# Four chained graph layers on one core: the low half of each graph's last block made after VectorE's degree product and sum

## The chip, the cores and the metric

The kernel runs on one core of a Trainium2 chip. A core has five engines that run their own instruction streams and meet only at semaphores: TensorE (PE, matrix products), VectorE (DVE), ScalarE (ACT), GpSimd (POOL) and SyncE (SP, which here only issues DMAs). The metric is the device time of one execution in microseconds, the median of several runs; lower is better.

## What is computed

There are 8 graphs of 2048 nodes with 64 features. Each graph has a dense fp32 adjacency matrix (2048 x 2048, 16 MB), so the whole input is 128 MB, and it is read three times. Four layers follow one another, each closed by a residual and a layer norm. The one that matters here is the first:

```python
Ws = 0.5 * (W + jnp.swapaxes(W, -1, -2))
A = jax.nn.sigmoid(U @ U.T)
K = Ws * A[None, :, :]
deg = jnp.maximum(K.sum(axis=-1), EPS)
d = jax.lax.rsqrt(deg)
K = K * d[:, :, None] * d[:, None, :]
return w_scale * jnp.einsum('bnm,bmc->bnc', K, x)
```

`W` is the adjacency matrix. Layer 1 multiplies the adjacency matrix with three hidden states, layer 2 multiplies its transpose with a projected state, layer 3 multiplies it once more and ends in statistics over all graphs.

## The kernel before

**Tiling.** A graph is cut into 16 stripes of 128 rows (`T` = 16, number `i`), and a stripe into 4 blocks of 512 columns (`Q` = 4, number `q`). For each block (a "unit") PE transposes four 128 x 128 tiles of the column strip into the PSUM tensor `turn` and multiplies the factors of U into `uu`. ACT copies `turn` into the fp16 tensor `at` (the high half, L814) and makes the gate, the sigmoid of `uu` (L817). DVE adds the row strip and the transposed block (the sum is the slot `k`, in the tensor `pair`, L1040), and makes the low half of the block in `at`: `turn` minus the high half, in fp16 (L1041). Then `k` is multiplied by the gate: by POOL for even `q` (L1473), where ACT adds up the rows afterwards (L823), by DVE for odd `q` (L1046), where the row sums come out with the product. High and low halves of the whole graph stay on the chip; layers 1 and 3 multiply with both, so the low half of a block isn't needed until after the whole first layer.

**Degrees.** When a stripe's four blocks are multiplied, DVE sums the four partial sums (`degree`: L1054, L1056), POOL raises the result to the power -1/2 (`d`, L1482) and scales the stripe's features with it (`v`, L1486), and PE multiplies `v` with the stripe's `k` blocks (L461). For stripe `i`, `degree` runs inside stripe `i + 1`, behind its first unit; the last stripe of a graph has none behind it, so its `degree` follows its last unit directly.

**Order.** Each engine's program is written out by hand and kept in order; nothing schedules it. On DVE, `layers_0_to_2` runs stripes 0 and 1, a loop over the pairs 1 to 7 of stripes (`dve.Fori(1, TP)`, `TP` = 8), `degree` of the last stripe, the scaled degrees `wd` (L1292), the centring of the features, and the norm of layer 0 (`norm(b, 0)`: L1085, L1101 and on). Graph 0 is written out once; graphs 1 to 7 are one loop around it (`dve.Fori(1, B)`, its branch has L1351). At the end of each graph PE finishes the layer-3 projection of the graph before (L488 into `acc`), multiplies the last `v` (L461), waits for `at_lo[3]`, the semaphore that the low half of block 3 raises, and projects layer 0 (`project_halves(0, ...)`, L488 into `side`). Ten filling products follow (L607), and then the first products of layer 1 with `at` (`x_pairs`, L563), which wait for the normed features (`x_lo`).

The waits of the graph's end, in PE's program:

```python
for q in range(KP):
    k_pair(n + T - 1, 1, q, last=True)
pe.wait_ge(at_lo[3], (b + 1) * T + OPEN)
project_halves(0, b, fold)
fill(acc[:, 0, :], 10)
```

Of the kernel before, what the change touches and what calls it, by code (L numbers as in the profile page):

```python
# [27 lines left out]
ALU = mybir.AluOpType  # L28
# [5 lines left out]
T = N // P  # L34
TP = T // 2
# [3 lines left out]
Q = N // W  # L39
# [11 lines left out]
def build(nc, x_in, adj, mask_in, ut, wscale, w0, w1, w2, wout, l2w, l3w, b0, b1, b2, bout, l2b, l3b,  # L51
          gamma, beta, ident_in, fold_in, pick_in, out):
    ctx = ExitStack()
    with ctx:
# [6 lines left out]
        def sems(name, n):  # L61
            return [sem(f"{name}{i}") for i in range(n)]
# [60 lines left out]
        turn, uu = side[:, :, 0, :], side[:, :, 1, :]  # L123
# [14 lines left out]
        at_lo = sems("at_lo", Q)  # L138
# [98 lines left out]
        def tiles(ap, h):  # L237
            return half(ap, h).rearrange("p (t c) -> p t c", c=C)

        def spread(ap, h):  # L240

            return ap[:, h * HALF:(h + 1) * HALF].unsqueeze(2).broadcast_to([P, HALF, C])
# [5 lines left out]
        def at_q(part_, i, q):  # L248

            return at[:, part_, bass.ds(i, 1), q * W:(q + 1) * W].rearrange("p a w -> p (a w)")  # L250
# [47 lines left out]
        def row_slot(s):  # L298

            return ht[:, :] if s else row_ring[:, :, :].rearrange("p q w -> p (q w)")  # L300
# [726 lines left out]

        @block.vector
        def _(dve):
            def unit(b, jj, s, q, first=False):  # L1030

                i = jj * 2 + s
                n = b * T + i
                dve.wait_ge(row_in[s * KP + q // 2], (b * TP + jj + 1) * 16)
                dve.wait_ge(at_hi[q], n + 1)
                if first and q == 0:
                    dve.wait_ge(l2_used, b * T - 1 + s + OPEN_L2)
                dve.wait_ge(k_used[q % KP], n - 1 + OPEN_K)
                k = k_slot[:, s, q * W:(q + 1) * W]
                nc.vector.tensor_tensor(k, row_slot(s)[:, q * W:(q + 1) * W], turn[:, q % 2, :], ALU.add).then_inc(row_used[q], 1)  # L1040
                nc.vector.tensor_tensor(at_q(1, i, q), turn[:, q % 2, :], at_q(0, i, q), ALU.subtract)\  # L1041
                  .then_inc(at_lo[q], 1)
                if q % 2:
                    dve.wait_ge(row_used[q], n + 1 + OPEN)
                    dve.wait_ge(gated[q], n + 1 + OPEN)
                    nc.vector.scalar_tensor_tensor(k, k, 1.0, gate[:, 1, :], ALU.mult, ALU.mult,  # L1046
                                                   accum_out=part[:, s, q:q + 1]).then_inc(k_done[q], 1)

            def degree(n, s):

                for q in (1, 3):
                    dve.wait_ge(k_done[q], n + 1 + OPEN)
                dve.wait_ge(k_summed, (n + 1) * 2)
                nc.vector.tensor_reduce(deg[:, s, 0:1], part[:, s, :], AX.X, ALU.add).then_inc(deg_sum, 1)  # L1054
                dve.wait_ge(deg_sum, n + 1)
                nc.vector.tensor_scalar(deg[:, s, 1:2], deg[:, s, 0:1], 0.5, DEG_EPS, ALU.mult, ALU.max)\  # L1056
                  .then_inc(deg_done, 1)
# [8 lines left out]
            def mean_x(b):  # L1066

                dve.wait_ge(x_in_done, (b + 1) * 16)
                nc.vector.tensor_reduce(mean[:, :], x0[:, :].rearrange("p (t c) -> p t c", c=C), AX.X, ALU.add)\
                  .then_inc(cent_sum, 1)  # L1070
                dve.wait_ge(cent_sum, b + 1)
                nc.vector.tensor_scalar(mean[:, :], mean[:, :], -1.0 / C, None, ALU.mult).then_inc(cent_mean, 1)
# [155 lines left out]
            def message(b, k, m):  # L1228
                n = (b * 2 + k - 1) * Q + m
                dve.wait_ge(msg_mm, n + 1)  # L1230
                nc.vector.tensor_tensor(rows[:, m % 2, :].rearrange("p (t h) -> p t h", h=H),  # L1231
                                        turn[:, m % 2, :].rearrange("p (t h) -> p t h", h=H),
                                        over_tiles(bias[:, k - 1, :], TQ, H), ALU.add).then_inc(msg_f, 1)
                dve.wait_ge(msg_f, n + 1)
                dve.wait_ge(msg_hi, n + 1)
                c = ORDERS[k][m]
                cols = slice(c * W, (c + 1) * W)
                nc.vector.tensor_tensor(pair[:, k - 1, 1, cols], rows[:, m % 2, :], pair[:, k - 1, 0, cols],
                                        ALU.subtract).then_inc(msg_lo, 1)

            def stripe(b, jj, s, first=False, start=False):

                unit(b, jj, s, 0, first=first)
                if not start:
                    degree(b * T + jj * 2 + s - 1, 1 - s)
                for q in range(1, Q):
                    unit(b, jj, s, q)

            def y_sums(b):

# [17 lines left out]
            def finish_weights():  # L1268


                for w in (wouts[:, :], l2ws[:, :], cbias[:, 0, :], cbias[:, 1, :]):
                    u_next(nc.vector.tensor_reduce(csum[:, 0:1], w, AX.X, ALU.add))
                    u_next(nc.vector.tensor_scalar(csum[:, 1:2], csum[:, 0:1], -1.0 / C, None, ALU.mult))
                    u_next(nc.vector.tensor_scalar(w, w, csum[:, 1:2], None, ALU.add))

                u_next(nc.vector.tensor_reduce(count[:, :], mask[:, :].rearrange("p (b t) -> p b t", t=T), AX.X, ALU.add))
                u_next(nc.vector.tensor_scalar(over[:, :], count[:, :], 1.0, None, ALU.max))
                u_next(nc.vector.reciprocal(over[:, :], over[:, :]))
                assert u[0] == U_STEPS

            def layers_0_to_2(b, with_stats=False):
                for s in range(2):
                    stripe(b, 0, s, first=True, start=(s == 0))
                mean_x(b)
                with dve.Fori(1, TP) as jj:
                    for s in range(2):
                        stripe(b, jj, s)
                degree((b + 1) * T - 1, 1)
                if type(b) is int and b == 0:
                    finish_weights()  # L1290
                dve.wait_ge(v_done, (b + 1) * T)
                nc.vector.tensor_scalar(wd[:, :], d[:, :], wsc[:, :], 0.5, ALU.mult, ALU.mult).then_inc(wd_done, 1)  # L1292
                dve.wait_ge(wd_done, b + 1)
                dve.wait_ge(cent_mean, b + 1)
                for h in range(2):
                    ins = nc.vector.tensor_tensor(tiles(x0, h), tiles(x0, h), spread(mean, h), ALU.add)
                ins.then_inc(cent_x, 1)
                norm(b, 0)
                if with_stats:
                    y_norm(b - 1)  # L1300
                for c in range(Q):
                    message(b, 1, c)
                if with_stats:
                    y_sums(b - 1)
                for c in range(Q):
                    message(b, 2, c)
                if with_stats:
                    y_squares(b - 1)
                norm(b, 1)
                norm_2(b)  # L1310

            def y_norm(b):
                for h in range(2):
                    dve.wait_ge(y_proj, b * 2 + 2)
                    if h == 0:
                        dve.wait_ge(y_out, (b + 2) * 16)
                    nc.vector.tensor_tensor(tiles(y, h), natural(3, h), over_tiles(cbias[:, 2, :], HALF, C),
                                            ALU.add).then_inc(y_bias, 1)
                for h in range(2):
                    r = rstd[:, 0, h * HALF:(h + 1) * HALF]  # L1320
                    dve.wait_ge(y_sq, b * 2 + h + 1)
                    nc.vector.tensor_reduce(r, tiles(tmp, h), AX.X, ALU.add).then_inc(y_var, 1)
                    dve.wait_ge(y_var, b * 2 + h + 1)
                    nc.vector.tensor_scalar(r, r, NORM_FLOOR ** 2, None, ALU.max).then_inc(y_floor, 1)
                for h in range(2):
                    dve.wait_ge(y_rstd, b * 2 + h + 1)
                    nc.vector.tensor_tensor(tiles(y, h), tiles(y, h), spread(rstd[:, 1, :], h), ALU.mult)\
                      .then_inc(y_done, 1)
# [19 lines left out]
            u_next(nc.vector.tensor_tensor(w0s[:, :], w0s[:, :], w0row, ALU.subtract))  # L1348

            layers_0_to_2(0)  # L1350
            with dve.Fori(1, B) as b:  # L1351
                layers_0_to_2(b, True)
# [251 lines left out]
```

## Time and profile before

| | |
|---|---|
| median of 3 runs | 2364.73 us (2364.33 to 2364.92) |
| profiled execution, its own time | 2365.29 us |
| its span, first to last instruction | 2363.5 us |
| mean granted TensorE clock | 0.991 |
| PE busy | 2179.8 us (92%) |
| DVE busy | 1267.9 us (54%) |
| ACT busy | 989.4 us (42%) |
| POOL busy | 593.4 us (25%) |
| DMA | 430.41 MB, mean 182 GB/s |

A graph takes about 280 us: some 110 us for the stripes of layer 0 (beside layer 3 of the graph before), which ends with the last stripe's degrees, and some 165 us for the rest. In the rows "idle before, releaser" in square brackets is how long the engine had waited and for what; "issue" means that it waited for nothing that the profile names. Durations of neighbouring DVE instructions overlap by some 0.08 us in the rows, as the next one starts before the last one's result is written.

### The profile page before, as it was taken

To read this page: it belongs to the slowest core of one execution; us is meant where nothing else is said; L and a number is where in the kernel's file an instruction comes from. 1 tells how busy PE (TensorE), PEld (TensorE's weight loads), DVE (VectorE), ACT (ScalarE), POOL (GpSimd) and SP (SyncE) were. 2 spreads that over 40 slices of the span, in tenths; PEclk is the share of its full clock that TensorE was granted. 3 is DMA by queue.
4 is the path that set the end of the run, shared out by engine and by line. 5 is a ranking of instruction groups with operands and counts; after the bars stand their busy time and mean duration, and the time that the engine had idled before them with its cause. 6 is when DMAs were issued, how large, how long until landed. Compare 5 with 4: busy or idle time off the path is not lost.

```text
span 2363.5 us, 41907 instructions
## 1 busy us (share of the span) xinstructions
PE 2179.8 (92%) x13007; PEld 1032.3 (44%) x13105; DVE 1267.9 (54%) x2653; ACT 989.4 (42%) x2097; POOL 593.4 (25%) x588
## 2 busy tenths in 40 slices
PE   4889999998999989899898999999898998999986
PEld 2344344453445434454444534444344543445454
DVE  7951199422982159721795119932398116962157
ACT  5831078212771048510683107820376104841036
POOL 2510045200532024400342004420144102530014
PEclk9999999999999999999999999999999999999998
DMA  8920688018970289414991178801896039931531
GB/s 239 325 100 18 232 285 284 36 45 297 300 240 27 107 290 307 151 45 174 296 308 59 45 262 279 288 24 61 303 301 201 27 118 312 306 119 45 213 144 72
DMA packets 337730, 430.41 MB, mean 182 GB/s; under 512 B 17234, under 2 KB 280404, under 8 KB 323156
## 3 DMA queue, kind: packets, MB, share of 16 engines
q1 hardware_dynamic: 335056, 419.79, 53.2%
q10 hardware_dynamic: 2564, 8.92, 1.1%
q8 instruction: 98, 1.61, 0.3%
q14 instruction: 12, 0.10, 0.0%
HBM read 416.58 MB, written 12.06 MB: 181 GB/s over the span
## 4 chain that ended last, share of the span: by engine, by line
PE 74%; DVE 9%; DMA 6%; issue 5%; ACT 3%; POOL 1%; ACTq 0%; POOLq 0%; DVEq 0%; SPq 0%
PE acc L563 12%; PE side L450 10%; PE acc L518 9%; PE acc L519 9%; PE acc L520 9%; PE acc L461 8%; PE acc L581 6%; DMA ht<-adj 3%; DMA col_ring<-adj 3%; PE side L508 2%; PE side L453 2%; DVE at L1041 2%; PE side L468 1%; ACT gate L817 1%; PE acc L488 1%
## 5 line engine op out<-in xcount | busy, mean ns | idle before, releaser
L1473 POOL TENSOR_TENSOR pair<-pair,gate 128x512 f32<-128x512 f32 x256 | 326.3, 1275 | 595.5 <-DVE pair L1040 568.5
L450 PE MATMUL side<-ident,col_ring 128*128 128x128 f32 x2048 | 336.2, 287 | 94.1 <-DVE at L1041 52.6
L563 PE MATMUL acc<-at,xs 128*64 128x512 f16 x3072 | 381.3, 388 | 25.9 <-DVE xs L1145 15.9
L518 PE MATMUL acc<-at,pair 128*128 128x512 f16 (+1 forms) x1024 | 388.4, 379 | 0.0
L519 PE MATMUL acc<-at,pair 128*128 128x512 f16 (+1 forms) x1024 | 388.1, 379 | 0.0
L520 PE MATMUL acc<-at,pair 128*128 128x512 f16 (+1 forms) x1024 | 388.1, 379 | 0.0
L450 PEld LDWEIGHTS side<-ident,col_ring 128*128 128x128 f32 x2048 | 216.6, 142 | 376.1 <-issue 243.5
L814 ACT ACTIVATE at<-side 128x512 f32 (+1 forms) x512 | 306.0, 598 | 170.7 <-PE side L450 162.2
L1041 DVE TENSOR_TENSOR at<-side,at 128x512 f32 (+1 forms) x512 | 349.3, 682 | 0.0
L817 ACT ACTIVATE gate<-side 128x512 f32<-128x512 f32 x512 | 305.1, 596 | 0.1
L461 PE MATMUL acc<-pair,v 128*64 128x512 f32 x1024 | 273.6, 618 | 13.2 <-POOL v L1486 7.1
L887 ACT ACTIVATE ht<-acc 128x512 f32<-128x512 f32 x64 | 38.2, 597 | 559.3 <-PE acc L520 559.3
L563 PEld LDWEIGHTS acc<-at,xs 128*64 128x64 f16 x3072 | 159.1, 111 | 211.0 <-issue 75.7
L1231 DVE TENSOR_TENSOR rows<-side,bias 128x512 f32<-128x512 f32 x64 | 44.1, 688 | 368.3 <-PE side L508 368.3
L1510 POOL TENSOR_TENSOR xs<-x,cbias 128x1024 f32<-128x1024 f32 x8 | 18.9, 2365 | 763.1 <-DVE x L1133 763.1
L1092 DVE TENSOR_TENSOR rows<-side,mask 128x512 f32<-128x512 f32 x16 | 11.1, 691 | 350.0 <-PE side L468 350.0
L1040 DVE TENSOR_TENSOR pair<-ht,side 128x512 f32<-128x512 f32 x256 | 175.3, 685 | 21.4 <-ACT at L814 16.2
L1040 DVE TENSOR_TENSOR pair<-row_ring,side 128x512 f32<-128x512 f32 x256 | 175.3, 685 | 20.6 <-ACT at L814 13.5
L1046 DVE SCALAR_TENSOR_TENSOR pair<-pair,gate 128x512 f32<-128x512 f32 x256 | 174.6, 682 | 0.0
L823 ACT ACTIVATE pair<-pair 128x512 f32<-128x512 f32 x256 | 161.9, 633 | 2.7 <-POOL pair L1473 2.2
L518 PEld LDWEIGHTS acc<-at,pair 128*128 128x128 f16 (+1 forms) x1024 | 100.7, 98 | 134.6 <-issue 22.3
L453 PE MATMUL side<-ur,ul 128*128 128x512 bf16 x414 | 158.6, 383 | 0.0
(182 smaller groups left out, 2169.4 us busy)
## 6 DMA issues: line engine op xcount, KB each, us to landing
col_ring<-adj SPq DMA_DIRECT2D x512, 256.0 KB, 4.8
row_ring<-adj SPq DMA_DIRECT2D x128, 512.0 KB, 5.4
ht<-adj SPq DMA_DIRECT2D x128, 512.0 KB, 5.4
pair<-adj SPq DMA_DIRECT2D x40, 1024.0 KB, 6.9
row_ring<-adj SPq DMA_DIRECT2D x32, 1024.0 KB, 4.8
col_ring<-adj SPq DMA_DIRECT2D x24, 1024.0 KB, 6.7
ht<-adj SPq DMA_DIRECT2D x16, 1024.0 KB, 7.1
xs<-adj SPq DMA_DIRECT2D x16, 512.0 KB, 4.5
```

The costliest lines, as they stand in the source:

```text
L450: mm = nc.tensor.transpose(turn[:, q % 2, t * P:(t + 1) * P], col_ring[:, q, t, :], ident[:, :])
L453: nc.tensor.matmul(uu[:, q % 2, :], ul[:, bass.ds(i * P, P)], ur[:, q * W:(q + 1) * W], start=True, stop=True).then_inc(uu_done[q], 1)
L461: mm = nc.tensor.matmul(acc[g * C:(g + 1) * C, q, :], v[:, s, :], k_slot[:, s, c:c + W], start=first, stop=last)
L518: nc.tensor.matmul(out_c, hi, at_q(0, j, c), start=start, stop=False)
L519: nc.tensor.matmul(out_c, hi, at_q(1, j, c), start=False, stop=False)
L520: return nc.tensor.matmul(out_c, lo, at_q(0, j, c), start=False, stop=stop)
L563: mm = nc.tensor.matmul(acc[g * C:(g + 1) * C, home, :], xs[:, i, part_ * C:(part_ + 1) * C], at[:, h, i, c:c + W], start=(first and n == ...
L814: nc.scalar.activation(at_q(0, i, q), turn[:, q % 2, :], ACT.Copy).then_inc(at_hi[q], 1)
L817: nc.scalar.activation(gate[:, q % 2, :], uu[:, q % 2, :], ACT.Sigmoid).then_inc(gated[q], 1)
L1040: nc.vector.tensor_tensor(k, row_slot(s)[:, q * W:(q + 1) * W], turn[:, q % 2, :], ALU.add).then_inc(row_used[q], 1)
L1041: nc.vector.tensor_tensor(at_q(1, i, q), turn[:, q % 2, :], at_q(0, i, q), ALU.subtract)\
L1473: nc.gpsimd.tensor_tensor(k, k, gate[:, 0, :], ALU.mult).then_inc(k_done[q], 1)
```

## The change

In all stripes but one per graph nothing moves. In the last unit (`q` = 3) of a graph's last stripe, the low half is left out of `unit` and made behind `degree`. To tell that stripe from the others, DVE's loop over pairs ends one pair earlier and the last pair is written out behind it, in graph 0 and inside the loop over graphs. No other engine's program changes.

```diff
-            def unit(b, jj, s, q, first=False):
+            def unit(b, jj, s, q, first=False, final=False):
 ...
-                nc.vector.tensor_tensor(at_q(1, i, q), turn[:, q % 2, :], at_q(0, i, q), ALU.subtract)\
-                  .then_inc(at_lo[q], 1)
+                if not final:
+                    split(n, i, q)
 ...
+            def split(n, i, q):
+
+                nc.vector.tensor_tensor(at_q(1, i, q), turn[:, q % 2, :], at_q(0, i, q), ALU.subtract)\
+                  .then_inc(at_lo[q], 1)
 ...
                 for q in range(1, Q):
-                    unit(b, jj, s, q)
+                    unit(b, jj, s, q, final=(final and q == Q - 1))
 ...
-                with dve.Fori(1, TP) as jj:
+                with dve.Fori(1, TP - 1) as jj:
                     for s in range(2):
                         stripe(b, jj, s)
+                for s in range(2):
+                    stripe(b, TP - 1, s, final=(s == 1))
                 degree((b + 1) * T - 1, 1)
+                split((b + 1) * T - 1, T - 1, Q - 1)
```

VectorE's program at the end of a graph (1 to 7), before. `pair` is `k`, `at` the low half (L1041), L1046 the product, L1054 and L1056 `degree`, L1285 the end of the loop over pairs, L1292 `wd`; in brackets stand the semaphores waited for:

```order
L1040 TENSOR_TENSOR pair<-ht,side 128x512 [waits k_used1,at_hi3,row_in3]
L1041 ISA
L1041 TENSOR_TENSOR at<-side,at 128x512
L1046 SCALAR_TENSOR_TENSOR pair,part<-pair,gate 128x512 [waits gated3,row_used3]
L1285 REGISTER_ALU
L1285 COMPARE_AND_BRANCH
L1052 REGISTER_ALU
L1053 REGISTER_ALU [waits k_done3,k_done1]
L1054 TENSOR_REDUCE deg<-part 128x1 [waits k_summed]
L1056 TENSOR_SCALAR deg<-deg 128x1 [waits deg_sum]
L1292 TENSOR_SCALAR wd<-d,wsc 128x16 [waits v_done]
```

The same place after. The low half now has L1051, `degree` L1059 and L1061, `wd` L1300:

```order
L1040 TENSOR_TENSOR pair<-ht,side 128x512 [waits k_used1,at_hi3,row_in3]
L1046 SCALAR_TENSOR_TENSOR pair,part<-pair,gate 128x512 [waits gated3,row_used3]
L1057 REGISTER_ALU
L1058 REGISTER_ALU [waits k_done3,k_done1]
L1059 TENSOR_REDUCE deg<-part 128x1 [waits k_summed]
L1061 TENSOR_SCALAR deg<-deg 128x1 [waits deg_sum]
L1051 TENSOR_TENSOR at<-side,at 128x512
L1300 TENSOR_SCALAR wd<-d,wsc 128x16 [waits v_done]
```

The low half stood between the sum and the product, and stands between `degree` and `wd`. The product, which waits for the sum (`row_used3`), is now directly behind it.

TensorE's program at the same place (unchanged): the last `v` products, then the projection that waits for the low half:

```order
L461 MATMUL acc<-pair,v 64x512 [waits v_done]
L461 MATMUL acc<-pair,v 64x512
L488 MATMUL side<-fold,ht 128x64 [waits evac,at_lo3]
L488 MATMUL side<-fold,ht 128x64 x7
```

VectorE's program where the loop over pairs ends, after. The rows behind the branch are the first of the pair that is written out; before, `degree` and `wd` followed there:

```order
L1046 SCALAR_TENSOR_TENSOR pair,part<-pair,gate 128x512 [waits gated3,row_used3]
L1290 REGISTER_ALU
L1290 COMPARE_AND_BRANCH
L1034 ISA
L1035 REGISTER_ALU [waits row_in0]
L1040 TENSOR_TENSOR pair<-row_ring,side 128x512 [waits k_used0,at_hi0]
L1051 TENSOR_TENSOR at<-side,at 128x512
```

With it the code between the two ends of DVE's loop over graphs grows from 216 to 246 rows of this listing.

## Rows read from the trace of the kernel before

**Rows 1.** The page: the chain that ended last, by engine.
```profile
PE 74%; DVE 9%; DMA 6%; issue 5%; ACT 3%; POOL 1%; ACTq 0%; POOLq 0%; DVEq 0%; SPq 0%
```

**Rows 2.** Timeline, graph 7's end: start, duration (us), engine, line, operation, [idle, releaser].
```profile
2086.80 0.62 ACT L817 ACTIVATE gate<-side 128x512 f32<-128x512 f32 x1
2087.02 0.69 DVE L1040 TENSOR_TENSOR pair<-ht,side 128x512 f32<-128x512 f32 x1 [0.27 <-issue]
...
2087.63 0.68 DVE L1041 TENSOR_TENSOR at<-side,at 128x512 f32 x1
...
2088.23 0.68 DVE L1046 SCALAR_TENSOR_TENSOR pair<-pair,gate 128x512 f32<-128x512 f32 x1
...
2089.11 0.16 DVE L1054 TENSOR_REDUCE deg<-part 128x1 f32<-128x4 f32 x1 [0.20 <-DVE pair L1046]
2089.31 0.15 DVE L1056 TENSOR_SCALAR deg<-deg 128x1 f32<-128x1 f32 x1
2089.54 0.55 POOL L1482 TENSOR_TENSOR d<-deg,half_neg 128x1 f32<-128x1 f32 x1 [2.02 <-DVE deg L1056]
...
2090.17 0.29 POOL L1486 TENSOR_TENSOR v<-y,d 128x64 f32<-128x64 f32 x1
...
2090.51 1.94 PE L461 MATMUL acc<-pair,v 128*64 128x512 f32 x8 [0.78 <-POOL v L1486]
...
2093.54 0.42 DVE L1085 TENSOR_TENSOR rows<-side,wd 128x256 f32<-128x256 f32 x1 [1.48 <-PE side L488]
2094.00 0.43 DVE L1101 TENSOR_TENSOR rows<-rows,y 128x256 f32<-128x256 f32 x1
```

**Rows 3.** Timeline, graph 4's end: the sum, ACT's row sums, the last products.
```profile
1250.08 0.69 DVE L1040 TENSOR_TENSOR pair<-ht,side 128x512 f32<-128x512 f32 x1
...
1251.44 0.19 ACT L823 ACTIVATION_READ_ACCUMULATOR pair<-pair 128x1 f32 x1
...
1253.57 1.94 PE L461 MATMUL acc<-pair,v 128*64 128x512 f32 x8 [0.46 <-POOL v L1486]
```

**Rows 4.** Timeline, graph 0's end, where other work follows `degree` on DVE.
```profile
131.62 0.19 ACT L823 ACTIVATION_READ_ACCUMULATOR pair<-pair 128x1 f32 x1
...
132.18 0.16 DVE L1054 TENSOR_REDUCE deg<-part 128x1 f32<-128x4 f32 x1
...
136.13 0.23 DVE L1292 TENSOR_SCALAR wd<-d,wsc 128x16 f32<-128x16 f32 x1
...
138.25 0.42 DVE L1085 TENSOR_TENSOR rows<-side,wd 128x256 f32<-128x256 f32 x1 [0.56 <-PE side L488]
```

**Rows 5.** All `v` (count, min/median/max ns); timeline of graph 7, `v` beside a product.
```profile
L1486 POOL TENSOR_TENSOR v<-y,d x128: 292/294/807, 35.3 to 2090.2; 128x64 f32 x112, 128x64 f32<-128x64 f32 x16
...
2084.86 0.68 DVE L1046 SCALAR_TENSOR_TENSOR pair<-pair,gate 128x512 f32<-128x512 f32 x1
2084.90 0.80 POOL L1486 TENSOR_TENSOR v<-y,d 128x64 f32 x1 [0.18 <-POOL d L1482]
```

**Rows 6.** Stretches: span, length, busy time of each engine, granted clock (PEclk), DMA.
```profile
424.40:427.80 3.40, 3.40 (x18) 1.48 (x16) 2.81 (x9) 0.42 (x2) 0.00 (x0) 0.50 0.00 0
```

**Rows 7.** Timeline: `wd` and ACT's first relu of layer 1, graphs 1 and 3.
```profile
415.50 0.23 DVE L1292 TENSOR_SCALAR wd<-d,wsc 128x16 f32<-128x16 f32 x1 [1.04 <-POOL v L1486]
...
442.27 1.09 ACT L887 ACTIVATE ht<-side 128x512 f32<-128x512 f32 x2 [3.08 <-PE side L497]
...
974.04 0.23 DVE L1292 TENSOR_SCALAR wd<-d,wsc 128x16 f32<-128x16 f32 x1 [1.03 <-POOL v L1486]
...
999.68 1.08 ACT L887 ACTIVATE ht<-side 128x512 f32<-128x512 f32 x2 [3.08 <-PE side L497]
```

**Rows 8.** The page: a queue, a transfer's landing; timeline where graph 2 begins on PE.
```profile
q14 instruction: 12, 0.10, 0.0%
...
col_ring<-adj SPq DMA_DIRECT2D x512, 256.0 KB, 4.8
...
586.26 0.63 PE L450 MATMUL side<-ident,col_ring 128*128 128x128 f32 x4 [0.71 <-DVE at L1041]
```

More of the change, by code:

```diff
@@ L1239, in message, with stripe @@
                                         ALU.subtract).then_inc(msg_lo, 1)
-            def stripe(b, jj, s, first=False, start=False):
+            def stripe(b, jj, s, first=False, start=False, final=False):
                 unit(b, jj, s, 0, first=first)
```

## The prediction, as put on record before the changed kernel was run

> **What bounds the kernel now.** I read the page first. PE is busy for most of the span, and the chain that ended last lies on PE for 74% and on DVE for 9% [rows 1]. So the time is PE's work plus the places at which PE waits, and the end of a graph is one of these. I then took the timeline there. The reader should follow one chain in it [rows 2]: DVE's last sum (2087.02, 0.69 us), the low half (2087.63), the product (2088.23, 0.68), the sum of the degrees (2089.11) and its scaling (2089.31), POOL's power (2089.54) and `v` (2090.17), and then PE's last products at 2090.51, which had waited for `v` for 0.78 us. From there it goes on without slack: PE's projection ends the 1.48 us wait of DVE's L1085 at 2093.54, and the norm that follows releases the first products of layer 1. Nothing else arrives late in this stretch, so what is cut from the chain ahead of `v` is cut from the kernel, up to the 0.78 us that PE waits there. The low half is part of the chain by its place alone: the product doesn't read it.
>
> **The change, part by part.** I work with graph 7 and then ask of each other graph whether it is different.
>
> Taken out ahead of the product: the low half. Back to back, the sum and the low half start 2087.63 - 2087.02 = 0.61 us apart, and the low half and the product 2088.23 - 2087.63 = 0.60 us; so the product starts 1.21 us behind the sum.
>
> Added: a wait that was covered. The product reads what the sum has written and waits for `row_used3`. Before, the low half lay between them; now the sum must have ended, and its semaphore must have come. The end is at 2087.02 + 0.69 = 2087.71. The trace has no sum with a product straight behind it, so I bound the gap by two dependent pairs on DVE: L1085 ends at 2093.96 and L1101 starts at 2094.00, a gap of 0.04 us; the product ends at 2088.91 and the sum of degrees follows after 0.20 us [rows 2]. The second pair has the reading of the accumulator and two register steps with their own waits in between, the first is a tensor operation behind a tensor operation, which is what we have here. I take 0.04 and keep 0.20 as the other end. The product then starts at 2087.75 instead of 2088.23: 0.48 us earlier (0.32 with the other gap).
>
> Other things that the product and the degree wait for: the gate of block 3 is ready at 2086.80 + 0.62 = 2087.42, ahead of 2087.75. `degree` also waits for ACT's row sums of block 2. They are tightest in graph 4 [rows 3]: ACT ends at 1251.44 + 0.19 = 1251.63; by the sum above DVE arrives at 1250.08 + 0.69 + 0.04 + 0.68 + 0.20 = 1251.69. It just fits. The register steps between product and degree stay, so I keep their 0.20.
>
> The low half in its new place costs DVE its 0.6 us behind the scaling of the degree: it starts some 0.2 us behind the start of L1056, so at 2088.83 + 0.2 = 2089.0 in new times, and ends at about 2089.7. `wd` has to wait for POOL's `v`, in new times until 2089.69 + 0.29 = 2089.98, and DVE was idle for 1.03 us there before. So it is hidden under POOL's power and `v`, with 0.3 us to spare, and costs nothing. If POOL were faster by that much it would start to cost. PE's projection waits for `at_lo3`, too, but only behind its last `v` products, so about 2 us after the low half is done. In PE's program only that projection stands behind the wait. No queue of SP, ACT or POOL is passed.
>
> POOL beside the low half: POOL's power and `v` ran beside an idle DVE and now run beside the low half. An operation of DVE can hold POOL up: `v` takes 0.80 us where it starts beside a product (19 of the 128 take 0.40 to 0.81), against a median of 0.29 [rows 5]. Beside the low half it never does: going through the timeline, 81 of the 128 overlap with L1041 and with no other operation of DVE, and all 81 took 0.29 us. I take nothing for it; its upper bound is 0.5 us a graph.
>
> PE's side: it can only use what it waits. That is 0.78 us in graph 7, and in five of the seven graphs of the loop it is 0.73 or more; in graph 4 [rows 3] and in graph 6 it is 0.46, because PE reaches the place later. So five graphs gain 0.48, two gain 0.46.
>
> Graph 0 is different [rows 4]. Its row sums end at 131.81, so `degree` can start at 131.85 at the earliest (with the same 0.04 us for a semaphore), 0.33 us before 132.18. And behind `degree` DVE has 3.6 us of work on the weights before `wd`, so there the low half is not hidden: `wd` moves from 136.13 to 136.13 - 0.33 + 0.6 = 136.4, the centring behind it ends (1.6 us later) at about 138.05, against L1085 at 138.25 before, which PE released. I take 0.2 us for graph 0.
>
> The written-out pair: the same instructions with constants for addresses, so it has fewer register steps; DVE waits for ACT in it (0.27 us at 2087.02), so this brings nothing. The code grows, see the rivals.
>
> The sum: 5 x 0.48 + 2 x 0.46 + 0.2 = 3.5 us; with the gap of 0.20 it is 7 x 0.32 + 0.1 = 2.3 us. The profiled execution took 2365.29 us (span 2363.5), so it would take 2361.8; it is 0.56 above the median of the runs, 2364.73, and the median goes to 2361.2.
>
> **What is late next** is the same chain, 0.48 us shorter. PE still waits 0.3 us for `v` in five graphs and about nothing in graphs 4 and 6.
>
> **The rivals.**
>
> *The clock decides over more than the change.* In graph 1 there is a stretch of 3.4 us at the start of layer 1's products with a granted clock of 0.50, so 1.2 instead of 2.4 GHz [rows 6]. Before it PE had waited 2.06 us for the norm. The stretch costs time: from `wd` to the first relu it is 442.27 - 415.50 = 26.77 us in graph 1, and 999.68 - 974.04 = 25.64 in graph 3, which has none [rows 7]: 1.13 us. Graphs 1, 2 and 6 have it, graphs 3, 4, 5 and 7 don't, although all seven wait the same 2.06 us. What differs is only when in the run the wait falls. The change moves these moments by 0.7 us in graph 1 to 3.5 in graph 7, so the pattern will be drawn anew. Two stretches fewer give 3.5 + 2.3 = 5.8 us, 2358.9; two more give 1.2 us, 2363.5; four more (all seven graphs) -1.0, 2365.7. For: the trace shows both outcomes with the same wait. Against a large effect: the runs before lie within 0.6 us, less than one stretch. I see no reason for fewer or for more, so it widens the range and doesn't move the middle.
>
> *A wait takes the low half's place.* If the product can't close up to the sum, or POOL loses 0.5 us beside the low half, or PE isn't there earlier, the gain shrinks to between 0 and 2.3 us: 2362.4 to 2364.7. Against: the rows above. For: in graphs 4 and 6 three engines arrive within 0.1 us of each other.
>
> *Slower: VectorE's code.* The loop over graphs grows on DVE from 216 to 246 rows of the program. So far its code stays in reach once it has been run: the instruction queue beside PE's moved 12 packets in the whole run, 0.10 MB, too few for a reload at each of six returns [rows 8]. If the longer loop no longer stays, each return waits for a transfer, and it waits at a bad place: where a graph begins, PE waits for DVE's first low half (0.71 us at 586.26) [rows 8]. the trace shows no wait for code, so the price is bounded by nothing below and above by what a transfer takes from issue to landing, 4.8 us for a column block [rows 8]. Half of that, 2.4 us at six returns, is 14.4 us, less the 3.5: 2375.6; the upper end is 2390. It decides the sign from 0.6 us a return, and passes +0.2% from 1.4 us.
> The Trainium skill ("Runtime: NRT & Kernel Launch", section "Instruction fetch mechanics") says that most engines hold 512 instructions in two blocks of 256, and that a taken branch out of these must fetch its target first. By that rule a loop of 216 or of 246 rows and its waits stays if it touches two blocks only, and the longer one is the likelier to touch a third; then the time is the 2375.6 above. That 12 packets sufficed agrees with the rule for the loop before; for the longer one nothing here shows it yet.
>
> *The change does nothing*, as the low half was hidden already: the rows speak against it, since DVE isn't idle between sum and product.
>
> **How the numbers follow.** Gain as worked out, with at most one clock stretch more or fewer: 0.55, and it gives 2360.1 to 2362.3; the predicted time is 2361.2. Two or more stretches fewer: 0.12 (2358.9 and below). Two or more stretches more: 0.13 (2363.5 and above). A new wait: 0.13 (2362.4 to 2364.7). Slower by code: 0.07 (above 2373 for most of it). The range of 2358.8 to 2365.0 leaves out the last, half of the second and a part of the third, 0.18 in all. 0.2%, about what a measurement of this kernel can tell from no change, is 4.7 us: faster means below 2360.0. The sum of 3.5 lies inside; with one stretch fewer it is 4.6, just inside too, with two it is out. So faster 0.17, same 0.77, slower 0.06.
>
> **What would show it.** In the trace after: from the last sum's start to the product's start 0.73 us instead of 1.21 (0.89 with the long gap); from that sum to `v` products of PE 3.0 instead of 3.49; the low half next to POOL's power, DVE's idle time before `wd` cut from 1.03 to about 0.3; `v` at 0.29; L1085's wait of 1.48 unchanged; the number of half-speed stretches counted and priced at 1.13 each; the instruction queue still near 12 packets, and PE's wait at the start of a graph near 0.7. The prediction is wrong if the product starts later than 0.9 us behind the sum, if `v` takes 0.8, if packets on that queue rise to dozens, or if the gain per graph is there and the median doesn't move with it, once the stretches are counted.

## The result, and the profile after

The changed kernel takes 2386.88 us (median of 5 runs, 2386.0 to 2391.21) against 2364.73 us before (5 runs, 2362.53 to 2367.64). The ratio is 1.0099 with a 95% interval of 1.0087 to 1.0111: 22 us slower. The forecast was 2361.2, the range 2358.8 to 2365.0. The profiled execution has a span of 2389.1 us against 2363.5, so the traces show 25.6 us to be explained (the table below adds up to it).

The place that was changed first: the timeline of the changed kernel at the end of graph 7 (start, duration in us, engine, line; L1051 is the low half, L1059 and L1061 `degree`, L1494 `v`), to be laid beside [rows 2].

```profile
2111.04 0.69 DVE L1040 TENSOR_TENSOR pair<-ht,side 128x512 f32<-128x512 f32 x1
...
2111.77 0.69 DVE L1046 SCALAR_TENSOR_TENSOR pair<-pair,gate 128x512 f32<-128x512 f32 x1
...
2112.66 0.16 DVE L1059 TENSOR_REDUCE deg<-part 128x1 f32<-128x4 f32 x1 [0.20 <-ACT pair L823]
2112.85 0.15 DVE L1061 TENSOR_SCALAR deg<-deg 128x1 f32<-128x1 f32 x1
2112.93 0.68 DVE L1051 TENSOR_TENSOR at<-side,at 128x512 f16<-128x512 f32 x1
2113.09 0.55 POOL L1490 TENSOR_TENSOR d<-deg,half_neg 128x1 f32<-128x1 f32 x1 [1.37 <-DVE deg L1061]
2113.72 0.29 POOL L1494 TENSOR_TENSOR v<-y,d 128x64 f32<-128x64 f32 x1
...
2114.04 0.23 DVE L1300 TENSOR_SCALAR wd<-d,wsc 128x16 f32<-128x16 f32 x1 [0.43 <-POOL v L1494]
2114.06 1.51 PE L461 MATMUL acc<-pair,v 128*64 128x512 f32 x6 [0.19 <-POOL v L1494]
```

The product starts 0.73 us behind the sum (before 1.21), PE's last products 3.02 us (before 3.49), `v` takes 0.29 us, and the low half ends at 2113.61, ahead of `v` at 2114.01. Here everything went as intended, and in all seven graphs of the loop: from the sum to `wd` it was 3.47 us in each, and is 3.00.

The loss is where a graph begins. The same view of the changed kernel around 866 us, the start of graph 3. L1217 is the last operation of a pass of DVE's loop over graphs, L1040 the first of the next:

```profile
865.36 0.96 DVE L1217 TENSOR_TENSOR xs<-x,xs 128x768 f16<-128x768 f32 x1 [0.91 <-ACT xs L962]
...
869.25 0.69 DVE L1040 TENSOR_TENSOR pair<-row_ring,side 128x512 f32<-128x512 f32 x1 [2.92 <-issue]
...
870.68 1.09 PE L450 MATMUL side<-ident,col_ring 128*128 128x128 f32 x4 [3.75 <-DVE at L1051]
...
871.90 0.60 ACT L814 ACTIVATE at<-side 128x512 f32 x1 [4.34 <-PE side L450]
```

The same two operations in the kernel before:

```profile
862.73 0.96 DVE L1212 TENSOR_TENSOR xs<-x,xs 128x768 f16<-128x768 f32 x1 [0.91 <-ACT xs L962]
863.65 0.69 DVE L1040 TENSOR_TENSOR pair<-row_ring,side 128x512 f32<-128x512 f32 x1
```

Between them 0.92 us had passed and now 3.89 pass. DVE waits 2.92 us for nothing that the profile names ("issue"), PE waits 3.75 us for DVE's low half, and ACT 4.34 us for PE. The page of the changed kernel has the cause in one line (queue, packets, MB), against 12 packets in [rows 8]:

```profile
q14 instruction: 43, 0.35, 0.0%
```

31 packets more, 5 for each of the 6 returns to the head of the loop and one over. The queue is VectorE's: only VectorE's program was changed, and TensorE's queue (q8) moved 98 packets in both kernels. The packets also fall where DVE waits. In the stretch from 866 to 870 us, which holds the wait above, the changed kernel has two of them:

```profile
q14 instruction: 2, 0.02, 1.0%
```

The other three of this pass come at 880, 983 and 1146 us. The kernel before has no packet on this queue from 504 to 2316 us, through all six returns.

The groups of DVE's sums by what ended the idle time, changed kernel and then before:

```profile
L1040 DVE TENSOR_TENSOR pair<-row_ring,side 128x512 f32<-128x512 f32 x256 | 175.6, 686 | 46.3 <-issue 28.7 <-ACT at L814 14.8 <-PE acc L461 0.7
```

```profile
L1040 DVE TENSOR_TENSOR pair<-row_ring,side 128x512 f32<-128x512 f32 x256 | 175.3, 685 | 20.6 <-ACT at L814 13.5 <-issue 4.7 <-PE acc L461 0.2
```

The 25.6 us, from start times in the two timelines (after minus before):

| part of the program | us |
|---|---|
| last sum to `wd`, graphs 1 to 7 (3.47 to 3.00 each) | -3.3 |
| last operation of a graph to the next one's first sum, six returns (5.54 to 23.39 in all) | +17.9 |
| stripes of graphs 2 to 7, which follow these | +4.5 |
| `wd` to the first relu, graphs 1 to 7 (three with a half-speed stretch before, six now) | +3.4 |
| up to graph 0's `wd` (136.13 to 138.57) | +2.4 |
| graph 0, `wd` to the first relu (25.89 to 24.70) | -1.2 |
| start of graph 1 (0.88 to 2.67), and its stripes (-0.9) | +0.9 |
| first relu to the last norm's end, all graphs | -0.6 |
| from graph 7's last norm to the end | +1.6 |

The fourth line is TensorE's clock (three stretches more at 1.13 us each), and there are stretches in a new place, too. Stretches of the changed kernel at a graph's beginning and behind a graph's end (span, length, busy time of each engine, then the granted clock, 0.50 in both, and DMA):

```profile
870.50:873.90 3.40, 3.22 (x13) 1.57 (x14) 3.12 (x7) 1.70 (x4) 1.32 (x2) 0.50 0.18 56
990.00:993.40 3.40, 3.40 (x20) 1.46 (x18) 2.37 (x9) 0.87 (x2) 0.00 (x0) 0.50 0.00 0
```

The first one begins at the end of PE's wait of 3.75 us at a return: 1.2 GHz at a place where the kernel before had 2.4 in all graphs. Five of the six returns have one. What they cost is part of the third line of the table, which also holds a scatter of 1 to 2 us a graph.

### The profile page after: what moved, and what is told of

Its sections match the earlier page's. It is cut to its first block, busy times and chain, and to the rows that moved or that the text cites. A ratio compares the mean times of both kernels' runs of the same rounds, so it can differ in the third digit from the quotient of the medians.

```text
span 2389.1 us, 41814 instructions
## 1 busy us (share of the span) xinstructions
PE 2195.6 (92%) x13007; PEld 1039.1 (43%) x13105; DVE 1269.7 (53%) x2653; ACT 989.8 (41%) x2097; POOL 593.4 (25%) x588
## 3 DMA queue, kind: packets, MB, share of 16 engines
q8 instruction: 98, 1.61, 0.3%
## 4 chain that ended last, share of the span: by engine, by line
PE 76%; DVE 9%; issue 6%; DMA 4%; ACT 3%; POOL 1%; ACTq 0%; DVEq 0%; POOLq 0%; SPq 0%
PE acc L563 14%; PE side L450 10%; PE acc L518 9%; PE acc L519 9%; PE acc L520 9%; PE acc L461 9%; PE acc L581 6%; PE side L453 3%; DMA ht<-adj 2%; PE side L508 2%; DVE at L1051 2%; DMA col_ring<-adj 1%; PE side L468 1%; ACT gate L817 1%; PE acc L488 1%
## 5 line engine op out<-in xcount | busy, mean ns | idle before, releaser
L563 PE MATMUL acc<-at,xs 128*64 128x512 f16 x3072 | 387.6, 393 | 25.2 <-DVE xs L1150 15.1
L1051 DVE TENSOR_TENSOR at<-side,at 128x512 f32 (+1 forms) x512 | 350.3, 684 | 0.0
L1040 DVE TENSOR_TENSOR pair<-row_ring,side 128x512 f32<-128x512 f32 x256 | 175.6, 686 | 46.3 <-issue 28.7
L1040 DVE TENSOR_TENSOR pair<-ht,side 128x512 f32<-128x512 f32 x256 | 175.6, 686 | 19.2 <-ACT at L814 13.8
L1046 DVE SCALAR_TENSOR_TENSOR pair<-pair,gate 128x512 f32<-128x512 f32 x256 | 174.9, 683 | 0.3
```

What stands on the lines that cost most here:

```text
L563: mm = nc.tensor.matmul(acc[g * C:(g + 1) * C, home, :], xs[:, i, part_ * C:(part_ + 1) * C], at[:, h, i, c:c + W], start=(first and n == ...
```

## The experiments

**Theory.** VectorE's code for a pass of the loop over graphs no longer stays loaded, so each return to its head has to wait until it is loaded again. Code comes in blocks (0.35 MB over 43 packets are 8.1 KB each), and what decides is how many blocks the loop touches: its length and where in a block it begins. I take a block as 128 instructions. By the records of DVE's queue the loop over graphs is 269 instructions long in the kernel before and 317 in the changed one, and it begins 42 later there, as graph 0's pair is written out too. The places in the loop where a new block begins are called its marks below. The times of the packets bear out the 128: at a return of the changed kernel the first packet comes behind the branch and the second when some 7 instructions of the new pass have been run, and the others at about 40, 167 and 296, some 128 apart. **Rivals:** the low half does harm at its new place; the written-out pair is slow in itself; only the length of the code counts.

**1. The pair written out, the low half left where it was.**

```diff
-                    stripe(b, TP - 1, s, final=(s == 1))
+                    stripe(b, TP - 1, s)
                 degree((b + 1) * T - 1, 1)
-                split((b + 1) * T - 1, T - 1, Q - 1)
```

> The last pair of stripes written out in graph 0 and in the loop over graphs, as in the change, but the low half left where it was, ahead of the product. Theory (code): VectorE's loop over graphs no longer stays loaded, so the loss comes from the longer code alone. This kernel then keeps the whole loss and lacks the gain of 3.5 us: 2390 us, some 43 packets on the instruction queue, and VectorE idle about 2.9 us at the start of graphs 2 to 7. Rival (place): the loss comes from the low half's new place, beside GpSimd's power and v or ahead of wd. Then it goes away here: 2364.7 us and about 12 packets.

2393.31 us, ratio 1.0117 (1.0100 to 1.0134); 43 packets. Timeline at graph 3's beginning:

```profile
865.13 0.96 DVE L1217 TENSOR_TENSOR xs<-x,xs 128x768 f16<-128x768 f32 x1 [0.91 <-ACT xs L962]
868.99 0.69 DVE L1040 TENSOR_TENSOR pair<-row_ring,side 128x512 f32<-128x512 f32 x1 [2.90 <-issue]
```

All of the loss is there without the move, and 6 us more by the medians, where the missing gain was to be 3.5; the intervals of the two ratios overlap, so the excess isn't shown. The place of the low half is cleared.

**2 and 3. The change in graph 0 alone, and in the loop over graphs alone.** One line chooses the graphs (here for graph 0):

```diff
+                moved = type(b) is int
-                with dve.Fori(1, TP - 1) as jj:
+                with dve.Fori(1, TP - 1 if moved else TP) as jj:
```

> The change in graph 0 alone; the loop over graphs is as before, but begins some 42 instructions later in VectorE's program. Theory (code, place and length count): the loop is as long as before and fits still, so 2364.5 us (0.2 less than before) and about 12 packets. Rival (only the length of all the code counts, or the written-out pair itself is slow): an eighth of the loss or more stays, 2368 us and up.

> The change in the loop over graphs alone, graph 0 as before: the loop is as long as in the change (about 317 instructions by my count of the trace) but begins some 42 instructions earlier. Theory (blocks): code is loaded in blocks of 8 KB, which is 128 instructions; in the changed kernel VectorE loads when about 28, 156 and 284 instructions of the loop have been run, so the loop touches four blocks; begun 42 earlier the marks are at 70 and 198, and 326 is past its end. It fits: 2361.4 us (seven graphs gain 0.46 to 0.48), about 12 packets. Rival (length alone decides): 2387 us and some 43 packets as in the change.

Graph 0 alone: 2366.1 us, ratio 1.0007 (0.9998 to 1.0017), 12 packets. The loop alone: 2363.14 us, ratio 0.9991 (0.9980 to 1.0003), 12 packets. Neither half of the change has the loss; together they have it. So it isn't a cost of the written-out pair, and not of the loop's length alone: the kernel with the change in the loop alone has the same loop as the changed one, 42 instructions nearer to the program's start. By its trace the move gains the same 0.47 us in each of seven graphs, but its median can't be told from no change. Its timeline at a graph's beginning shows no wait:

```profile
582.32 0.96 DVE L1217 TENSOR_TENSOR xs<-x,xs 128x768 f16<-128x768 f32 x1 [0.91 <-ACT xs L962]
583.26 0.69 DVE L1040 TENSOR_TENSOR pair<-row_ring,side 128x512 f32<-128x512 f32 x1
```

**4, 5 and 6. The changed kernel, its loop moved by 60, 100 and 128 instructions.** The added fills stand in graph 0, where DVE waits for PE:

```diff
+                if type(b) is int:
+                    for k in range(60):
+                        nc.vector.memset(spare[:, k:k + 1], 0.0)
                 for c in range(Q):
                     message(b, 2, c)
```

> The changed kernel with 60 one-column fills of a spare buffer added on VectorE in graph 0 only, where it waits some 20 us for TensorE, so that they cost nothing themselves and only move the loop over graphs 60 instructions further. Theory (blocks): the marks move from 28, 156, 284 to 96, 224, 352 of 317 instructions; the loop fits with more code than the changed kernel has: 2361.2 us, about 12 to 14 packets. Rival (length alone): 2387 us, 43 packets or more.

> The changed kernel with 100 fills of a spare buffer in graph 0 where 60 made the loss vanish. Theory (blocks of 128): the marks are at 28 - 100 + 128 = 56, 184 and 312 of a loop of 317, so the loop reaches into a fourth block again by about 5 instructions: about 2387 us and some 43 packets. Rivals: blocks of another size, or a loop that fits once it is moved far enough: 2361 us. My marks are read from the times of the loads and may be off by some 5 to 10 instructions, so this one is near its edge.

> The changed kernel with 128 fills of a spare buffer in graph 0, where 60 and 100 made the loss vanish. Theory (blocks of 8 KB = 128 instructions): a shift by exactly one block puts the marks back where they are in the changed kernel, so the loop touches four blocks again: about 2387 us and some 44 packets. Rival (the loop fits as soon as it begins late enough, or blocks are of another size): 2361 us and 14 packets.

| added | 0 | 60 | 100 | 128 |
|---|---|---|---|---|
| us | 2386.88 | 2363.67 | 2360.94 | 2388.7 |
| ratio to before | 1.0099 | 0.9989 | 0.9986 | 1.0101 |
| 95% interval | 1.0087 to 1.0111 | 0.9976 to 1.0002 | 0.9974 to 0.9997 | 1.0082 to 1.0120 |
| packets | 43 | 13 | 14 | 44 |

Sixty useless instructions make the changed kernel 23 us faster, and 28 more than 100 make it 28 us slower again. That settles blocks against length, and it fits a block of 128 instructions. The run with 100 didn't come as expected: I had put the marks of the changed kernel at 28, 156 and 284 instructions of the loop, so that with 100 added the loop would have reached 5 instructions into a fourth block. It didn't, so by this theory my marks, read from the times of the loads, are at least 5 too early; the true first mark is at 33 or later, and before 61, where the changed kernel would fit. The start of graph 3 with 128 added, where the sum has L1041:

```profile
865.25 0.96 DVE L1218 TENSOR_TENSOR xs<-x,xs 128x768 f16<-128x768 f32 x1 [0.91 <-ACT xs L963]
869.13 0.69 DVE L1041 TENSOR_TENSOR pair<-row_ring,side 128x512 f32<-128x512 f32 x1 [2.92 <-issue]
```

With 100 added the same two operations are 0.95 us apart (581.06 and 582.01 at graph 2), as in the kernel before.

**7 and 8. The kernel before, with 80 and with 30 fills inside the loop over graphs.** The same edit, made to the kernel before, with the condition the other way round (`type(b) is not int`).

> The kernel before with nothing moved or written out; only 80 one-column fills of a spare buffer are added to VectorE's program inside the loop over graphs, at a place where it waits some 20 us for TensorE. Theory (blocks): in the kernel before VectorE's marks are at about 70, 198 and 326 instructions of a loop of 269; with 80 more the loop is 349 long and passes the mark at 326, so it touches four blocks and is loaded anew at each of six returns: about 2390 us, some 43 packets, VectorE idle for about 3 us where graphs 2 to 7 begin. Rival (the loss belongs to the writing-out of the pair, for instance through its different addresses): 2364.7 us.

> The same with 30 fills instead of 80. Theory (blocks): the loop is 299 long and stays short of the mark at 326: 2364.7 us and 12 packets. Rival (any added code in the loop costs in proportion to its length): 30/80 of what 80 cost, so about 2374 us.

With 80: 2390.87 us, ratio 1.0101 (1.0070 to 1.0132), 42 packets. With 30: 2366.04 us, ratio 0.9998 (0.9983 to 1.0014), 12 packets. So the loss can be made in the kernel before without writing out or moving anything, and it is a step, not a slope: 30 cost nothing and 80 cost 26 us by the medians. (The kernel before has its third mark 42 instructions later than the changed one. That a loop of 349 instructions reaches it puts the changed kernel's first mark before 51.) The start of graph 3 with 80:

```profile
865.68 0.96 DVE L1213 TENSOR_TENSOR xs<-x,xs 128x768 f16<-128x768 f32 x1 [0.91 <-ACT xs L963]
869.57 0.69 DVE L1041 TENSOR_TENSOR pair<-row_ring,side 128x512 f32<-128x512 f32 x1 [2.94 <-issue]
```

**9 and 10. The clock, and a version that beats both.** Both have more filling products on PE behind the projection of layer 0; the first is made from the version with the change in the loop alone, the second from the kernel before.

```diff
-                fill(acc[:, 0, :], 10)
+                fill(acc[:, 0, :], 17)
```

> The version with the change in the loop over graphs alone (2363.14 us against 2364.79), and 17 filling products on TensorE instead of 10 ahead of the first products of layer 1. Ten fills took 2.33 us and TensorE then waited 2.06 us; 17 take 3.9 us, so some 0.5 us of waiting is left and nothing is delayed. Theory: the half-speed stretches behind this wait vanish, each worth 1.13 us; three of seven graphs had them before, so with the 3.3 us of the move 2364.8 - 3.3 - 3.4 = 2358.1 us. Rival (the stretches come from something else, or the fills delay the products by being queued ahead of them): 2361.5 us or more.

> The kernel before with 17 filling products instead of 10, and nothing else: the clock's part by itself. Theory: 2364.8 - 3.4 = 2361.4 us, and no stretch at 1.2 GHz behind the end of a graph. Rival: no change, 2364.8 us. The difference from the version above to this one is the move's own worth: 3.3 us expected.

The kernel before with 17 fills: 2360.27 us, ratio 0.9974 (0.9962 to 0.9986). The change in the loop alone with 17 fills: 2353.48 us, ratio 0.9957 (0.9943 to 0.9970), the fastest of all, 11 us below the kernel before. Timeline of PE in this one, graph 7 (L607 are the fills):

```profile
2081.76 3.84 PE L607 MATMUL acc<-at,ident 128*128 128x512 f16 x17
2086.16 5.37 PE L563 MATMUL acc<-at,xs 128*64 128x512 f16 x48 [0.55 <-DVE xs L1150]
```

The wait of 2.06 us is 0.55 now, and in both kernels all seven graphs take 25.64 or 25.65 us from `wd` to the first relu: no half-speed stretch is left there. The gain from it (4.6 us by the medians, 3.4 expected) is the clock's own part. The step from the kernel before with 17 fills to the other, the move's own worth, was to be 3.3 us and is 6.8 by the medians and 4.0 by the two ratios, whose intervals overlap. So its size isn't settled by the times. In the traces the move gives 3.3 (seven times 0.47); the stripes and the time from the first relu to the last norm vary by 1 to 2 us a graph in every kernel. Of the three versions with the move in seven graphs, 10 fills and no loads, only the changed kernel with 100 added is below the kernel before by more than its interval.

## Why the prediction was wrong

**The step that failed** is the cost of the longer code. The sum has the written-out pair at nothing and leaves the code to a rival, "Slower: VectorE's code", with a chance of 0.07 and a time outside the range. That rival is what happened, and the move's gain of 3.3 us was lost in it. The working named the mechanism, the place and the sign: the longer loop may no longer stay loaded, and PE waits for DVE where a graph begins. It priced a return at 2.4 us (half of a column block's 4.8), 2375.6 in all. Measured are 2.98 us for the return itself (17.9 / 6), 0.8 more in the stripes that follow (4.5 / 6), and more half-speed stretches at 1.13. What it held against the rival, that all of the code had stayed loaded in the kernel before (12 packets), bears on that kernel alone. The lengths to look at were 269 instructions and 317 with the change, and not the 216 and 246 rows of a listing that has waits in brackets and repeated rows merged. In blocks of 128 either loop touches three or four, but the first touches four at 12 of the 128 places where it could begin, and the second at 60. That four are too many is known from the runs, and the trace of before couldn't tell it; with it the chance would have been near one half, not 0.07.

The Trainium skill ("Runtime: NRT & Kernel Launch", section "Instruction fetch mechanics") describes two blocks of 256 instructions, 16 KiB each, for such an engine. The prediction took the 12 packets of [rows 8] as agreeing with it, but the same row has 0.10 MB over 12 packets, some 8 KB each. The traces differ from the page, and they decide: packets of 8.1 KB, half of those on PE's queue (98 for 1.61 MB, 16.4 KB each), and a loss that comes back after a shift of 128. With two blocks of 256, a loop of 317 would touch a third for 60 neighbouring positions out of 256, so shifts of 0 and 128 couldn't both lose. That a taken branch out of what is held waits for its target agrees: 2.9 us each time.

**Right, with its number:** the product closes up to the sum with a gap of 0.04 us (2111.73 to 2111.77), the gate and ACT's row sums just fit (in graph 7 it was ACT, ending at 2112.47, that released `degree`), the low half is hidden and `v` stays at 0.29, and seven graphs gain 0.47 us each (forecast 0.48 and twice 0.46). **DVE's idle time before `wd`** was to be 0.3 us and is 0.43. **L1085's wait** was to stay 1.48, and is 1.48.

**Graph 0** was to gain 0.2 us. Its last sum to `wd` takes 0.36 us longer (5.91 to 6.27) where 0.27 had been worked out: `degree` starts 0.25 us earlier and not 0.33, as it follows 0.13 us behind the end of ACT's row sums and not 0.04. From the last sum to L1085 it is 7.92 us against 8.04, a gain of 0.12. The clock moves this graph by 1.2 us, so the gain can't be seen in the time.

**The clock rival** was rightly said to draw the pattern anew: six stretches behind the ends of the seven graphs instead of three, 1.13 us each. It wasn't foreseen that a new wait brings new ones at a graph's beginning. The scatter was wider than I took it to be: the kernel before, in the 25 runs beside the first four experiments, lies between 2361.4 and 2372.18, where three runs had shown 0.6 us.

## What to carry to other kernels

Before a loop is unrolled or a pass written out, count the instructions between the loop's head and its branch on each engine, waits and register steps too, and look up how many packets the engine's instruction queue moves now: a loop that stays loaded can lose everything a reordering gains by a few dozen instructions more, and the loss is a step that depends on where the loop begins. Where the packets rise with the number of returns, move the code ahead of the loop or shorten the loop before changing the order again. A wait of about 2 us on TensorE behind which work at half the clock begins is worth filling, if the fills end before the awaited data arrive.

## What the runs showed of the hardware beyond that

VectorE's code arrived in packets of 8.1 KB and TensorE's in packets of 16.4 KB. A loop of 317 instructions cost 5 packets at each return and 2.9 us of waiting when it lay badly, and nothing when it was moved by 60 or 100 instructions. The five packets come behind the branch, after some 7 instructions and after about 40, 167 and 296: the block that the branch goes to, and at the beginning of each block the one behind it. With that, a loop that touches four blocks asks for five, and it would stay loaded if five were held; a loop of three asks for four, and it stayed. So it looks as if four blocks are held. That is argued from the counts and the times of the packets and wasn't tested by itself.
